# FFN activations of the first three token tiles transposed on TensorE instead of through DRAM, and sums for the pair products placed elsewhere

### Which function is being tuned?

```python
def _weight_quant(w):
    scale = 1.0 / clip(mean(abs(w)), 1e-05)
    return clip(round(w * scale), -1.0, 1.0) / scale
def _act_quant(x):
    scale = 127.0 / clip(max(abs(x), axis=-1, keepdims=True), 1e-05)
    return clip(round(x * scale), -128.0, 127.0) / scale
def _bitlinear(x, w):
    return einsum('bsi,oi->bso', _act_quant(x), _weight_quant(w))

x = x + attn(_layernorm(x))              # x: (4, 4096, 1024) f32
h = _layernorm(x)
gate = silu(_bitlinear(h, w_gate))       # w_gate, w_up: (4096, 1024)
up = _bitlinear(h, w_up)
x = x + _bitlinear(gate * up, w_down)    # w_down: (1024, 4096)
```

### What was edited?

For tiles 0 to 2 `hqs` no longer goes through DRAM. In tile t (1 to 3) TensorE transposes the former tile's block g in step oc = g + 2, eight 128x128 transposes into the PSUM bank `Tb`, and VectorE copies the bank to `hqT`. Tiles 3 to 15 go through DRAM as before. The sums of weight blocks that VectorE made between the steps of tiles 4 to 6 now stand ahead of its additions of the down products of tiles 1, 2 and 3; set 3 stays in tile 7. GpSimd's sums move from tiles 4 to 7 to tiles 5 and 6. The first activation sum of each pair is made within step 5 of the tile behind the pair (the last pair's at the end of tile 15) instead of at the head of the pair's additions.

```diff
--- before.py
+++ after.py
@@ -39,6 +39,8 @@
 
 
 PAIR0 = 2
+
+NPT = 3
 
 FIRST_D = (4, 4)
 
@@ -753,6 +755,18 @@
     gfree = {0: [at("TQ", late_q[3])], 1: [at("TQ", late_q[3])]}
     ufree = {0: [at("TQ", late_q[4])], 1: [at("TQ", late_q[4])]}
 
+    def hqe(t, g):
+        return ("hqT", t, g // 2) if g % 2 else ("hqe", t, g)
+
+    def pe_hqt(t, g):
+        for c in range(CH):
+            o = g * D + c * 128
+            pe(lambda e, c=c, o=o: e.transpose(
+                Tb[:, c * 128:(c + 1) * 128], hqs[:, o:o + 128], identb[...]),
+               [at("hq", t, g), t_free[0]] if c == 0 else (),
+               ("HT", t, g) if c == CH - 1 else None)
+        t_free[0] = at(*hqe(t, g))
+
     def pe_half(t, oc, out, w8, after, done):
         a = aqT[:, (t % 2) * D:(t % 2 + 1) * D]
         for c in range(CH):
@@ -790,6 +804,8 @@
                     t_free[0] = at("cm", t + 1, 1)
             if LAG < t < TQ - 1 and oc == 1:
                 pe_ctx(t + 1, 2, KB[0], at("cm", t + 1, 0))
+            if 0 < t <= NPT and 2 <= oc < 6:
+                pe_hqt(t - 1, oc - 2)
             if t + 1 < TQ and oc == 6:
                 pe_at(t + 1)
             if (t, oc) == FIRST_D:
@@ -904,7 +920,7 @@
     for t in range(TQ):
         if t + 2 < TQ:
             load_eld(t + 2)
-        if t:
+        if t > NPT:
             hq_out(t - 1)
             hq_back(t - 1)
         if t > LAG:
@@ -1322,15 +1338,17 @@
     def dv_downs(t):
         for d in down_at(t):
             if d[0] == "D":
-                dv_y(d[1], 0)
-                dv_y(d[1], 1)
+                l = ws_down[d[1]]
+                for h in range(2):
+                    for k, j in l[h * len(l) // 2:(h + 1) * len(l) // 2]:
+                        w_sum(dv, k, j)
+                    dv_y(d[1], h)
                 continue
             p = d[1]
             for m in d[2]:
                 if m == MORD[0]:
                     for k in (2 * p, 2 * p + 1):
                         dv_dsc(k)
-                    dv_e(p, 1)
                 dv_yp(p, m)
                 if m == 3:
                     dv_e(p, 2)
@@ -1348,6 +1366,13 @@
             x2, KB[1 + h], hsc[:, 8 * (t % 4) + 3:8 * (t % 4) + 4], x2,
             op0=ALU.mult, op1=ALU.add),
            [at("down", t, h), at("dsc", t)], ("y", t, h))
+
+    def dv_hqe(t, g):
+
+        b, o = hqT_at(t, 8 * g)
+        dv(lambda e: e.tensor_copy(b[:, o:o + D], Tb),
+           [at("HT", t, g), at("Q", TQ - 1), at("EQ", TQ - 2)] +
+           [at("eqs", TQ - 1 - k) for k in range(NEQ)], hqe(t, g))
 
     def dv_h(t, oc):
         s, s2, k = 8 * (t % 2), 4 * (t % 2), oc // 2
@@ -1377,11 +1402,10 @@
            [at("hc", t)], ("hs", t))
 
 
-    ws_dve = {}
-    for j in range(8):
-        ws_dve[(4, 4 + j) if j < 4 else (6, j - 4)] = [(2, j)]
-        ws_dve[5, j] = [(1, j)]
-        ws_dve[7, j] = [(3, j)]
+
+    ws_dve = {(7, j): [(3, j)] for j in range(8)}
+    ws_down = {1: [(1, j) for j in range(8)], 2: [(2, j) for j in range(4)],
+               3: [(2, j) for j in range(4, 8)]}
 
     for t in range(TQ):
         if t == 1:
@@ -1407,12 +1431,18 @@
                     dv_ln2c(t + 1)
                 if oc == 6:
                     dv_aqt(t + 1)
+                if oc == 5 and t % 2 == 0 and 2 * PAIR0 + 2 <= t < TQ:
+                    dv_e(t // 2 - 1, 1)
+            if 0 < t <= NPT and 2 <= oc < 6:
+                dv_hqe(t - 1, oc - 2)
             if (t, oc) == FIRST_D:
                 dv_y(0, 0)
                 dv_y(0, 1)
             for k, j in ws_dve.get((t, oc), ()):
                 w_sum(dv, k, j)
         dv_hscale(t)
+        if t == TQ - 1:
+            dv_e(TQ // 2 - 1, 1)
         dv_downs(t)
     dv_downs(TQ)
 
@@ -1506,7 +1536,8 @@
         ac(lambda e: e.activation(
             hqs[:, g * D:(g + 1) * D], hmid[:, g * D:(g + 1) * D],
             ACTF.Copy, bias=-ROUND32, scale=1.0),
-           [at("hr", t, g)] + ([at("hst", t - 1, g // 2)] if t else
+           [at("hr", t, g)] + ([at("HT", t - 1, g) if t <= NPT else
+                                at("hst", t - 1, g // 2)] if t else
                                [at("EQ", TQ - 4), at("EQ", TQ - 2)]),
            ("hq", t, g))
 
@@ -1548,8 +1579,7 @@
             unit_gp(n)
     gp_xb(0)
     gp_xb(1)
-    ws_pool = {4: [(0, j) for j in range(4)], 5: [(0, j) for j in range(4, 8)],
-               6: [(4, j) for j in range(4)], 7: [(4, j) for j in range(4, 8)]}
+    ws_pool = {5: [(0, j) for j in range(8)], 6: [(4, j) for j in range(8)]}
     for t in range(TQ):
         if t:
             for g in range(4):
```

### What does the profiler show before the change?

One profiled execution on the slowest core, in us unless ns is written; L12 is line 12 of the kernel. 1 busy time (PEld: TensorE's weight loads), 2 busy tenths in 40 slices (PEclk: granted clock), 3 DMA queues, 4 the chain that ended last, 5 costly groups with the idle time before them and its releaser, 6 DMA issues.

```text
span 1145.9 us, 13460 instructions; the slowest of 8 cores (1111.0 to 1145.9 us)
## 1 busy us (share of the span) xinstructions
PE 1051.5 (92%) x5282; PEld 492.1 (43%) x5318; DVE 735.6 (64%) x1281; ACT 498.6 (44%) x603; POOL 249.6 (22%) x148
## 2 busy tenths in 40 slices
PE   4898889999999989866999799989999999999998
PEld 2344434554444444423434344434444444444443
DVE  4527645666666478554655855897876776776645
ACT  3535777878888646463531221212222222222220
POOL 0000002023523401363414310431302202210210
PEclk9999999999999999978999989999999999999999
DMA  8996997699979943998913531315225314404313
GB/s 274 289 327 219 336 342 289 234 319 310 338 258 332 303 111 112 140 201 189 195 37 83 120 70 50 83 37 111 65 64 120 91 29 120 95 16 92 92 37 110
DMA packets 201503, 190.22 MB, mean 166 GB/s; under 512 B 169824, under 2 KB 173920, under 8 KB 194016
## 3 DMA queue, kind: packets, MB, share of 16 engines
q1 hardware_dynamic: 179584, 162.10, 50.9%
q10 hardware_dynamic: 21856, 27.27, 8.5%
HBM read 139.01 MB, written 29.36 MB: 147 GB/s over the span
## 4 chain that ended last, share of the span: by engine, by line
PE 55%; DVE 17%; ACT 10%; DMA 9%; POOL 4%; issue 3%; ACTq 1%; SPq 0%; DVEq 0%; POOLq 0%
PE ps L759 25%; PE ps L546 12%; PE ps L731 11%; DMA wst<-wdT 4%; PE ps L709 4%; DVE hmid L1355 2%; ACT ek L1422 2%; DVE nm L961 2%; DVE hmx L1363 2%; DVE lg L957 2%; DMA wst<-wuT 2%; ACT wst L476 1%; POOL hmid L1542 1%; ACT wu L490 1%; ACT wg L490 1%
## 5 line engine op out<-in xcount | busy, mean ns | idle before, releaser
L759 PE MATMUL ps<-wg,aqT 128*128 128x512 fp8e4 x1024 | 250.9, 389 | 24.7 <-ACT silu L1496 22.3
L759 PE MATMUL ps<-wu,aqT 128*128 128x512 fp8e4 x1024 | 245.3, 383 | 13.7 <-DVE hmid L1355 13.7
L1496 ACT ACTIVATE silu<-ps,l 128x512 f32<-128x512 f32 x128 | 87.3, 685 | 297.9 <-PE ps L759 278.1
L1355 DVE SCALAR_TENSOR_TENSOR hmid<-ps,l,silu 128x512 f32<-128x512 f32 x128 | 95.8, 748 | 135.4 <-PE ps L759 69.6
L759 PEld LDWEIGHTS ps<-wg,aqT 128*128 128x128 bf16 x1024 | 99.9, 100 | 141.8 <-ACT silu L1496 23.8
L759 PEld LDWEIGHTS ps<-wu,aqT 128*128 128x128 bf16 x1024 | 101.0, 99 | 139.2 <-DVE hmid L1355 15.7
L1542 POOL TENSOR_SCALAR hmid<-hmid,hsc 128x1024 f32<-128x1024 f32 x64 | 81.4, 1289 | 284.0 <-DVE hsc L1376 220.1
L462 POOL TENSOR_SCALAR wst<-wst,msum 128x2048 f32<-128x2048 f32 x42 | 84.6, 2018 | 183.8 <-DMA wst<-wuT 83.3
L546 PE MATMUL ps<-wck,xT 128*128 128x512 bf16 x510 | 116.8, 383 | 6.7 <-ACT vst L1439 6.6
L1506 ACT ACTIVATE hqs<-hmid 128x1024 bf16<-128x1024 f32 x64 | 67.1, 1056 | 93.8 <-POOL hmid L1542 92.5
L546 PE MATMUL ps<-wv,xT 128*128 128x512 bf16 x423 | 100.2, 388 | 2.5 <-DVE wcq L998 1.1
(11 more groups left out here) (141 smaller groups left out, 1287.0 us busy)
## 6 DMA issues: line engine op xcount, KB each, us to landing
wst<-wuT SPq DMA_DIRECT2D x26, 1024.0 KB, 14.5
wst<-wgT SPq DMA_DIRECT2D x26, 1024.0 KB, 9.4
xr<-x_own SPq DMA_DIRECT2D x32, 512.0 KB, 7.8
wst<-wdT ACTq DMA_DIRECT2D x16, 1024.0 KB, 10.0
s_hq<-hqs SPq DMA_DIRECT2D x32, 512.0 KB, 4.1
wst<-wdT SPq DMA_DIRECT2D x13, 1024.0 KB, 9.3
xr<-x_oth SPq DMA_DIRECT2D x16, 512.0 KB, 12.2
y<-xr SPq DMA_DIRECT2D x16, 512.0 KB, 3.5
```

The lines of the kernel that those rows point to most:

```text
L759: pe(lambda e, c=c: e.matmul(out, a[:, c * 128:c * 128 + 128], w8[:, c * DI + 512 * oc:c * DI + 512 * oc + 512], start=(c == 0), stop=(c = ...
L1355: dv(lambda e: e.scalar_tensor_tensor(hmid[:, 512 * oc:512 * oc + 512], U[oc % 2], l2[:, s + 6:s + 7], sl, op0=ALU.mult, op1=ALU.mult), [a ...
L1496: ac(lambda e: e.activation(silu[:, (oc % 2) * 512:(oc % 2) * 512 + 512], G[oc % 2], ACTF.Silu, bias=0.0, scale=l2[:, s + 5:s + 6]), [at(" ...
```

### How fast was the old version?

| | us |
|---|---|
| median of three runs | 1144.9 (1136.17 to 1146.13) |
| the profiled execution's own time | 1148.52 |
| its span, slowest core (core 6) | 1145.9 |
| spans of the eight cores | 1111.0 to 1145.9 |

### Did it help?

Change in run time: -1.3%.

The kernel after the change takes 1126.59 us (median of four runs, 1126.12 to 1127.81); the kernel before took 1142.94 us beside it. The ratio is 0.9866, 95% interval 0.9818 to 0.9915: faster by 1.3%. In the profiled execution the eight cores end between 1114.3 and 1125.3 us, where before they ended between 1111.0 and 1145.9 us: the late cores end earlier, and some of the early cores end later.

A forecast was written before the change was run, and what follows sets the result against it. The prediction took tiles 1 to 3 to be bound by DMA, not TensorE. From 1144.9 us it added 8 for transposes and took off 24 there and 10 for the sums: 1119 us, range 1098 to 1138.

The forecast's parts named there:

- the first tiles are held by DMA: Tiles 1 to 3 (455 to 577 us): late loads of down weights hold the chain; about 24 of 36 us lost come back.
- the transposes cost 8 us: Tiles 1 to 3: 96 added transposes at 0.084 us each take 8 us of TensorE in all.
- the other cores had lost less: Cores that end earlier have probably lost less, which limits the gain of the slowest; no size given.
- net 16: Tiles 1 to 3: about 24 us come back against 8 us of added transposes, net 16 us.
- VectorE has room for the copies: Tiles 1 to 3: twelve copies of 0.68 us add 8 us on VectorE, which has room there.
- The strongest way to a slower kernel: Transposes between gate and up products wait for late GpSimd and ScalarE activations, loads stay slow: about 1158 us; slower, chance 0.06.
- the sums give back some 10 us in tiles 5 to 7: Second stretch, 631 to 775 us: moving sums behind down products, where VectorE waits, gives some 10 us back.
- VectorE's sums stood between the steps: Second stretch, 631 to 775 us: VectorE's sums stood between steps of only 3.47 us of matmuls; part of some 10 us.

### Why was the prediction right in its number and half wrong in its reasons?

**What made the kernel faster.** It is the new places of the sums. With them alone the kernel took 1125.62 us (ratio 0.9877, interval 0.9837 to 0.9918), with the whole change 1126.59 us; with the transposes alone it took 1143.69 us (ratio 1.0015, interval 0.9978 to 1.0052). The prediction gave 1119 us, range 1098 to 1138, and put 16 us of 26 down to the transposes and 10 to the sums. The measured gain is 16.4 us, within the range; the shares were not those. That the number held is partly luck: the transposes as built brought nothing, and a part of the sums that the prediction hadn't priced, 7.3 us, stood in for some of it.

**That the first tiles are held by DMA: right in kind, and in size for the execution that it read.** The prediction read that loads of down weights hold tiles 1 to 3 of the slowest core, which would be freed once the activations leave the DMA queues, with some 24 us to win. After the change these loads landed in 5.6 us in place of 13.1, and TensorE no longer waited for a late silu (22.3 us before). With the transposes spread over four PSUM banks no core took more than 96.9 us for the three tiles, 5.4 us of that for the transposes themselves (12 blocks of 0.45 us); the slowest core before took 115.9. That is 115.9 - (96.9 - 5.4) = 24.4 us won. In the profiles of the three kernels that kept the route through DRAM and moved sums alone, the slowest in these tiles took 105.0, 111.5 and 112.7 us, so that 13.5 to 21.2 us were to be won there. The DMA share, from which the prediction argued, doesn't tell which core loses: core 7, which took 92.8 us, had 0.94 to 0.97 in tiles 2 and 3.

**That the transposes cost 8 us: wrong, and this is the step that failed.** The prediction priced them as matmul time alone. Their own time was even less, 5.4 us, but all four blocks of a tile go through one PSUM bank, and TensorE, which takes its work in order, waited 4.4 us in tile 2 and again in tile 3 for VectorE's copy of the first block. Behind the wait the granted clock of the tile was 0.91 to 0.95. With four banks and nothing else changed, the median core took 95.6 us for the three tiles in place of 109.1, and the kernel 1108.55 us in place of 1126.59: one bank cost 13.5 us in these tiles. So of some 24 us won the slowest core kept 9.7 (115.9 to 106.2), and a core that had lost little to DMA was made slower by 15.8 us. The cores drew together, and the one that came last from the stage before now ended last: with the transposes alone it was a core that started its FFN at 425.2 us, where the slowest core before had started at 420.3. The time of the slowest core, which is what is measured, didn't move (1143.69 us). The prediction had named this limit, that the other cores had lost less, but gave it no term. With four banks the transposes brought 17.1 us over the sums alone (1125.62 to 1108.55), close to the net 16 that the prediction had given them: what was wrong was the price of the one bank, not the idea.

**That VectorE has room for the copies: wrong by its average.** It was busy for about 24 of 36.5 us of tile 2, but the copy stood behind a product whose silu ScalarE made late. What counted was when the copy's turn came, not how much room there was. The strongest way to a slower kernel, as the prediction put it, was that TensorE would wait among the gate and up products behind late work of ScalarE and GpSimd while the loads stay slow. The first half came true, with the copy in place of the activations; the second half didn't.

**That the sums give back some 10 us in tiles 5 to 7: right for those tiles in size, and short by what lies behind them.** The medians of the tiles say 10.7 us there (157.4 to 146.7), which the weight sums alone also show (157.4 to 146.3). The reason given was that VectorE's sums stood between the steps. The traces put more on GpSimd's. In TensorE's wait of 9.7 us in tile 5 before, VectorE's small operations that were held up beside GpSimd's sums take 7.3 us, and one VectorE sum 1.2; and in tile 7, where a set of VectorE's sums stayed, TensorE's waits for VectorE's products, 4.1 us before, went with GpSimd's sums. What the prediction left out is the activation sum of each pair. In its old place at the head of a pair TensorE waited 1.6 us for it in each of the tiles 8, 10, 12 and 14, and these tiles took 1.8, 1.8, 1.8 and 1.9 us more than after the change; moved alone, it took the same 7.3 us from every core, and the kernel to 1130.49 us (ratio 0.9896). With it alone put back into the whole change the kernel took 1134.37 us in place of 1126.59. The waits were in the trace of the kernel before; the prediction went by the stretch up to 775 us only.

**What stays open.** The parts don't add up in the measured time: 9.9 us for the activation sum alone, 15.9 for the weight sums alone, 14.9 for both. In the tiles that they touch they nearly do (7.3 and 11.1, together 18.0), and each of the three intervals takes in what its tiles say, so the differences may be noise. Part of that noise is seen in tiles 1 to 3 of whichever core is slowest, which took between 105.0 and 115.9 us in the profiled executions with the route through DRAM; why the loads are late on one core and not on another wasn't tried. How the gain of the weight sums divides between VectorE's and GpSimd's is read from the traces only; no run moved one without the other.

### What carries over to other kernels?

When work moves from DMA to TensorE, price the whole loop through the PSUM bank: who empties it, where that copy stands in its engine's order, and what the instructions ahead of it wait for; here three more banks won 13.5 us in three tiles, with the copy at its old place in VectorE's order. Where the time is that of the slowest of several cores, compare the same tiles on the slowest and on the fastest core before summing gains and costs: the one may win what the other pays. And a short wait that comes back in every later tile, here 1.6 us four times, gave 7.3 us, near half of the whole gain.

### What did the runs show of the hardware that was not expected?

Small VectorE operations with two tensor inputs in SBUF became seven to eleven times longer while GpSimd summed weight blocks. In the chain of waits of the whole change, tile 6, the Newton steps of the next tile's layer norm on 128x1 tiles (L1198 and L1204 have two tensor inputs, L1201 one) stood beside GpSimd sums of 2.0 us each:

```profile
700.60 1.47 DVE nw L1198
...
702.09 0.17 DVE nw L1201
...
702.28 1.75 DVE l L1204
...
704.05 1.94 DVE nw L1198
```

The usual time of L1198 in this trace is 0.22 us (the median of 45) and that of L1204 0.16 us; those with one input stayed at 0.17 us. Each long one ends within 0.02 us of the end of a GpSimd sum. This chain held the product of the step, and TensorE waited 6.1 us for it, its longest wait in tiles 5 to 7. In the kernel before the same chain met GpSimd's sums in tile 5, with one of VectorE's own sums (L1318) behind it, and TensorE waited 9.7 us:

```profile
650.69 1.94 DVE nw L1182
...
652.84 1.75 DVE l L1188
...
654.62 1.94 DVE nw L1182
...
658.42 1.21 DVE wsm L1318
```

After the change the sums of tile 5 begin at 647.5 us on this core, 3 us after that tile's chain, and TensorE doesn't wait in tile 5 at all. TensorE's waits for such a product in tiles 5 to 7 of core 6, before and after:

```profile
PE ps L759 <- DVE hmid L1355: 13.7, 4, 9.7
```

```profile
PE ps L773 <- DVE hmid L1380: 6.1, 1, 6.1
```

That is 7.6 of the 11.9 us that these tiles lost on this core. The collision of this chain isn't gone: before, every core met it in tile 5, and TensorE waited 7.0 to 9.8 us there; after, six cores meet it in tile 6 and two in tile 5, with a wait of 4.0 to 7.0 us. What is gone is the meeting in tile 7, where GpSimd's sums stood beside the set of VectorE's sums that stays there. One of these took 3.02 us in place of 1.22, and TensorE waited 4.1 us in that tile:

```profile
754.23 3.02 DVE wd L1318
```

The Trainium skill, page "SBUF — State Buffer", section "SBUF: two separate sides", says that VectorE and GpSimd share one pair of ports as an exclusive lock, held for a whole instruction, and that a VectorE operation with two SBUF inputs needs it against a GpSimd operation that reads SBUF; this trace agrees, 1.47 to 1.94 us against 0.16 to 0.22.

TensorE's granted clock fell after the waits: it was 0.91 to 0.95 in tiles 2 and 3 on all eight cores with one bank and waits of 4.4 us, and 1.00 in the same tiles with four banks. Behind one of these waits it stood at 0.50 (1.2 of 2.4 GHz) from 510.4 to 513.7 us, and the 16 matmuls there took 5.04 us where 3.45 us is usual. In tile 1, where no wait for the copy was longer than 2.8 us, it was 1.00 on all eight cores.
